# Patch stage of a vision tower: the split image parts stored as column pairs, read by TensorE 8 bytes apart

### Which function is being tuned?

```python
patches = X.reshape(B, C, 8, 28, 8, 28).transpose(0, 2, 4, 1, 3, 5).reshape(B, 64, 3 * 28 * 28)
tokens = jnp.einsum('bpi,hi->bph', patches, W) + b            # W: 128 x 2352
tokens = jnp.concatenate([cls, tokens], axis=1)
h = tokens * pos_embed[None, :, :]
h = h + attn(layernorm(h))                                    # three convolution stages over 65 tokens
h = h + ffn(layernorm(h))                                     # 16 experts, top 1
```

### Which lines change?

The view through which both splits write the rings has the four columns of a chunk as 2 pairs: for each pair all 512 tokens follow one another, and the two columns of a token lie side by side, 8 bytes together. The splits write in the order token, pair, column. TensorE reads one column of a pair for all tokens, so 4-byte elements 8 bytes apart. The same elements are read, written and multiplied in the same order as before; the waits are the same.

```diff
+JE = 2
-        x_chunk = x_raw.rearrange("p s (t j) -> p s t j", j=PATCH)
-        hi_chunk = ring_hi[:].rearrange("p r (j t) -> p r t j", j=CK)
-        lo_chunk = ring_lo[:].rearrange("p r (j t) -> p r t j", j=CK)
+        x_chunk = x_raw.rearrange("p s (t k a e) -> p s k t a e", k=NCK, a=CK // JE, e=JE)
+        hi_chunk, lo_chunk = (q[:].rearrange("p r (a t e) -> p r t a e", a=CK // JE, e=JE) for q in (ring_hi, ring_lo))
+        hi_cols, lo_cols = (q[:].rearrange("p r (a t e) -> p r a e t", a=CK // JE, e=JE) for q in (ring_hi, ring_lo))
...
-                    act.activation(hi_chunk[0:ROWS, n % 2], x_chunk[0:ROWS, u, :, k * CK:(k + 1) * CK], ACT.Copy
+                    act.activation(hi_chunk[0:ROWS, n % 2], x_chunk[0:ROWS, u, k], ACT.Copy
...
-                dve.tensor_tensor(lo_chunk[0:ROWS, r], x_chunk[0:ROWS, u, :, k * CK:(k + 1) * CK],
+                dve.tensor_tensor(lo_chunk[0:ROWS, r], x_chunk[0:ROWS, u, k],
                                   hi_chunk[0:ROWS, r].bitcast(F32), ALU.subtract).then_inc(low_parts_ready, 1)
...
-                                ins = pe.matmul(ps[:, u, :], w[:, a:a + HID], ring_hi[:, r, j * GT:(j + 1) * GT],
+                                ins = pe.matmul(ps[:, u, :], w[:, a:a + HID], hi_cols[:, r, j // JE, j % JE],
...
-                            ins = pe.matmul(ps[:, u, :], w_hi[:, a:a + HID], ring_lo[:, r, j * GT:(j + 1) * GT],
+                            ins = pe.matmul(ps[:, u, :], w_hi[:, a:a + HID], lo_cols[:, r, j // JE, j % JE],
```

More of the change, by code:

```diff
@@ L1143, in _ @@
                         act.wait_ge(low_parts_ready, n0 - 1)
-                        act.activation(hi_chunk[0:ROWS, r], x_chunk[0:ROWS, u, :, k * CK:(k + 1) * CK], ACT.Copy
+                        act.activation(hi_chunk[0:ROWS, r], x_chunk[0:ROWS, u, k], ACT.Copy
                                        ).then_inc(high_parts_ready, 1)
```

### What does the profiler show before the change?

How to read it: one execution, slowest core, us unless ns; L and a number is a source line. 1 busy time by engine, 2 the same in 40 slices (tenths; PEclk the granted TensorE clock), 3 DMA queues, 4 the chain that set the end, 5 groups by cost and what they waited for, 6 DMA issues and landing times. The chain is left out here.

```text
span 598.2 us, 7901 instructions
## 1 busy us (share of the span) xinstructions
PE 445.6 (74%) x2665; PEld 338.6 (57%) x2665; DVE 486.9 (81%) x697; ACT 380.4 (64%) x444; POOL 162.2 (27%) x197
## 2 busy tenths in 40 slices
PE   3337787777787777677666769999917879999994
PEld 3125554555555555454444449898915657766663
DVE  4439998989899989898877774345999998999997
ACT  2169998989899989894988883333214454344431
POOL 6000000000000000602043134343262556656665
PEclk9759999999999999998787659897966998999999
DMA  8979896969695969875000017888000000000001
GB/s 230 178 163 205 183 196 139 198 123 199 139 201 119 199 129 183 303 131 64 1 1 1 0 21 100 119 109 118 12 2 2 0 11 8 19 19 19 18 19 37
DMA packets 56571, 58.55 MB, mean 98 GB/s; under 512 B 6264, under 2 KB 53704, under 8 KB 56032
## 3 DMA queue, kind: packets, MB, share of 16 engines
q1 hardware_dynamic: 55600, 57.70, 49.2%
q10 hardware_dynamic: 944, 0.53, 0.3%
HBM read 55.79 MB, written 7.10 MB: 105 GB/s over the span
## 5 line engine op out<-in xcount | busy, mean ns | idle before, releaser
L1278 DVE TENSOR_TENSOR ring_lo<-arena,ring_hi 84x2048 fp32r<-84x2048 f32 x56 | 215.6, 3887 | 32.3 <-ACT ring_hi L1133 18.5
L1144 ACT ACTIVATE ring_hi<-arena 84x2048 fp32r<-84x2048 f32 x42 | 162.1, 3925 | 16.1 <-DMA arena<-in_x_dram 8.9
L1486 PE MATMUL ps<-ring_lo,w_hi 128*128 128x512 f32 x224 | 67.5, 423 | 57.9 <-DVE ring_lo L1278 57.8
L1480 PE MATMUL ps<-ring_hi,w_hi 128*128 128x512 f32 x224 | 90.8, 405 | 20.0 <-ACT ring_hi L1133 18.0
L1480 PE MATMUL ps<-ring_hi,w_lo 128*128 128x512 f32 x224 | 90.0, 402 | 0.0
L1486 PEld LDWEIGHTS ps<-ring_lo,w_hi 128*128 128x128 f32 x224 | 38.6, 191 | 86.5 <-DVE ring_lo L1278 81.0
L1579 PEld LDWEIGHTS ps<-arena 128*128 128x128 bf16 x1152 | 78.1, 173 | 2.6 <-issue 1.3
L783 DVE COPY_PREDICATED arena<-arena,ps 128x512 f32<-128x512 int32 x99 | 72.1, 734 | 7.7 <-ACT arena L614 0.7
L1579 PE MATMUL ps<-arena 128*128 128x64 bf16 x1152 | 78.3, 232 | 0.0
L1067 POOL MEMSET arena<- 64x1536 f32 x8 | 10.7, 1377 | 233.7 <-DVE ring_lo L1278 233.5
L949 PE MATMUL ps<-w_hi,ring_hi 128*128 128x512 f32 x132 | 59.8, 453 | 7.5 <-DVE arena L783 7.4
(11 more groups left out here) (176 smaller groups left out, 647.0 us busy)
## 6 DMA issues: line engine op xcount, KB each, us to landing
arena<-in_x_dram SPq DMA_DIRECT2D x192, 196.0 KB
arena<-toeplitz_copies SPq DMA_DIRECT2D x48, 192.0 KB, 7.6
toeplitz_copies<-toeplitz_rows SPq DMA_DIRECT2D x1, 4572.0 KB
out_dram<-h SPq DMA_DIRECT2D x14, 128.0 KB, 2.4
arena<-in_L_tok_W_dram SPq DMA_DIRECT2D x1, 1176.0 KB, 6.5
con<-in_constants_dram SPq DMA_DIRECT2D x1, 297.5 KB, 2.9
arena<-in_L_attn_W_proj_dram ACTq DMA_DIRECT2D x1, 256.0 KB, 6.7
arena<-in_L_attn_W_filt_dram ACTq DMA_DIRECT2D x1, 192.0 KB, 6.9
```

The source lines that it names most:

```text
L1144: act.activation(hi_chunk[0:ROWS, r], x_chunk[0:ROWS, u, :, k * CK:(k + 1) * CK], ACT.Copy).then_inc(high_parts_ready, 1)
L1278: dve.tensor_tensor(lo_chunk[0:ROWS, r], x_chunk[0:ROWS, u, :, k * CK:(k + 1) * CK], hi_chunk[0:ROWS, r].bitcast(F32), ALU.subtract).then_ ...
L1480: ins = pe.matmul(ps[:, u, :], w[:, a:a + HID], ring_hi[:, r, j * GT:(j + 1) * GT], start=(k == 0 and j == 0 and w is w_hi), stop=False)
L1486: ins = pe.matmul(ps[:, u, :], w_hi[:, a:a + HID], ring_lo[:, r, j * GT:(j + 1) * GT], start=False, stop=(k == NCK - 1 and j == CK - 1))
```

### How fast was the old version?

| what | value |
| --- | --- |
| time, median of 3 runs | 597.5 us (596.08 to 598.92) |
| span of the profiled execution | 598.2 us |
| busy in the span | PE 445.6 us (74%), DVE 486.9 us (81%), ACT 380.4 us (64%), POOL 162.2 us (27%) |
| first split starts, last split ends | 34.9 us, 274.5 us (56 chunks) |
| DVE `ring_lo` (L1278), x56 | mean 3,887 ns, idle before 32.3 us |
| ACT `ring_hi` (L1144), x42 | mean 3,925 ns, idle before 16.1 us |
| PE `ring_lo` products (L1486), x224 | idle before 57.9 us, of that 57.8 us released by DVE `ring_lo` |
| second group's loads | issued from 37.1 us; ScalarE begins on them at 64.0 us |
| image loads | 192 of 196 KB |
| expert weights | loaded once, behind the second group, 1 MB |

### Faster or slower?

The kernel now needs 11.2% more time.

The kernel takes 666.3 us after the change (median of 4 runs, 664.66 to 666.38), against 596.8 us before in the same comparison (4 runs, 596.08 to 598.92). The ratio is 1.112 (95% interval 1.108 to 1.115): slower by 69.5 us. The profiled execution has a span of 664.6 us, before it was 598.2.

A forecast was written before the change was run, and what follows sets the result against it. Image loads were to bound the patch stage: after group 0, 5 us for expert weights, six loads of 24.1 us and seven chunks at 2.8 us make 169 us instead of 210, 41 us less, so 556 us, range 543 to 580.

The forecast's parts named there:

- The splits set the pace of the kernel before: Patch stage before the change: ScalarE and VectorE busy 27.37 and 27.88 of 30 us, 4.1 to 4.3 us a chunk.
- as pairs they would take 2.3 to 2.7 us: Patch stage, writing a chunk's high or low part: 2.3 to 2.7 us for either split, no longer the limit.
- the image loads would be the limit: Patch stage: loading a group of 24 loads, 4.82 MB, takes 24.1 us, or 3.4 us a chunk, above TensorE's 2.74.
- forecast: 41: Patch stage after group 0: seven groups take 169 us where they took 210, 41 us less, and the kernel's end follows.
- TensorE would stay at 2.74 us a chunk: Patch stage matmuls: seven steps take 1.60 us, so a chunk's twelve take 2.74 us.
- the doubling: TensorE's read 8 bytes apart doubles a step: 5.5 us a chunk, about 665 us; held unlikely, chance of slower overall 0.10.
- the strongest way to the other side: TensorE's spaced read in the patch stage costs more: about 665 us if doubled, near 573 us at ratio 1.4; slower 0.10.
- 1.4 to be a ceiling: TensorE's read per column, 12 bytes apart against adjacent: at 1.4 times, 3.8 us a chunk, ending near 573 us.

### Why was the prediction wrong?

A step is the distance between the starts of two matmuls of 512 columns, a chunk is twelve such matmuls, and the splits are ScalarE's copy and VectorE's subtraction that write a chunk's high and low part. The main cause of the 69.5 us is TensorE's read of columns 8 bytes apart: at the full granted clock a step takes 0.451 us in place of 0.229 us, so a chunk takes TensorE 5.41 us, where before the splits let one through about every 4.3 us, and TensorE becomes the limit of the stage. Shown from both sides: with the pair writes kept and the read put back to adjacent columns the kernel took 560.7 us, and with the writes put back to single columns and the spaced read kept it took 668.3 us.

Point by point, the forecast being 556 us:

- *The splits set the pace of the kernel before, and as pairs they would take 2.3 to 2.7 us.* Right, or a little better: 2.29 us on VectorE and 2.12 us on ScalarE. ScalarE's copy changed only in how it writes, and went from 3.93 to 2.12 us with 8 bytes written together. VectorE also reads the high part back in the changed order, so how much of its gain is the write's is not shown.
- *Behind them the image loads would be the limit, 24.1 us a group.* Right where TensorE's read costs nothing more: with the pair writes and adjacent reads each group came 23.4 us after the last one on average, TensorE left the stage at 234.07 us, 42.9 us earlier than before (forecast: 41), and the kernel took 560.7 us. In the changed kernel it did not come to that, since 7 chunks of 5.41 us are 37.9 us a group.
- *TensorE would stay at 2.74 us a chunk.* This is the step that failed: it measured 5.41 us, since the spaced read was taken to cost TensorE nothing. The forecast named the doubling as the strongest way to the other side and gave its time, about 665 us (measured 666.3), but held it unlikely.
- *The row it was judged by.* A matmul of 384 plain float columns 12 bytes apart showed 1.4 times the duration per column of one with 512 adjacent ones, and the forecast took a closer spacing to be milder and 1.4 to be a ceiling. Both inferences fail. The cost has no such slope: 8 bytes apart, 16 bytes apart and pairs 16 bytes apart took 0.451, 0.460 and 0.451 us a step, while runs of four adjacent columns 32 bytes apart took 0.233 us, and the kernel with them 561.4 us. And the row was of another kind of matmul, on plain floats where the rings hold the rounded format `fp32r`, as the timeline of the kernel before shows:

```profile
15.96 1.13 PE L1458 MATMUL ps<-arena 128*128 128x512 f32 x2
...
17.01 1.22 PE L1459 MATMUL ps<-arena 128*64 128x384 f32 x2
```

The first pair takes 1.05 us from start to start of the next, so 1.03 ns a column with its columns adjacent. The matmuls of the patch stage take 0.229 / 512, or 0.45 ns a column: they ask for columns at more than twice the rate, so a ratio read beside the slow kind says little about the fast one. The two kinds do not even share one price. In the trace the second matmul of the 384-column pair starts 0.54 us after the first, 1.41 ns a column, while the spaced read of the patch stage takes 0.451 / 512, or 0.88 ns, which would have been hidden altogether behind 1.03. Why plain floats pay more is open; no run timed them at several spacings. For the matmuls of the patch stage the clock shows, measured, how a slow matmul hides the read. At the start of the stage the granted clock is 0.50, its lower level of 1.2 GHz, after TensorE had stood idle for 18.0 us before the change and 16.5 us after it. First the window and the timeline of the kernel before, then of the kernel after:

```profile
39.00:42.00 3.00, 2.97 (x7) 2.40 (x8) 2.92 (x1) 3.00 (x1) 0.00 (x0) 0.50 0.92 210
```

```profile
40.05 0.63 PE L1480 MATMUL ps<-ring_hi,w_hi 128*128 128x512 f32 x1
...
41.76 0.63 PE L1480 MATMUL ps<-ring_hi,w_hi 128*128 128x512 f32 x1
```

```profile
39.00:42.00 3.00, 3.00 (x8) 2.06 (x7) 2.89 (x2) 1.10 (x2) 0.00 (x0) 0.50 0.97 211
```

```profile
38.43 0.64 PE L1481 MATMUL ps<-ring_hi,w_hi 128*128 128x512 f32 x1
...
40.69 0.64 PE L1481 MATMUL ps<-ring_hi,w_lo 128*128 128x512 f32 x1
```

At 1.2 GHz the adjacent read takes 1.71 / 4 = 0.43 us a step and the spaced one 2.26 / 5 = 0.45 us, a difference of 6%. At 2.4 GHz the adjacent read halves to 0.229 us and the spaced one stays at 0.451 us. The spaced read of these matmuls thus has a price of its own, 0.88 ns a column, which the clock does not move; it doubles a matmul only where the adjacent read would take half of that.

The Trainium skill, on its page "Advanced Engine Details and Errata", section "SBUF Cachelines", says of the 16-byte lines of SBUF, the on-chip memory that holds the rings: "Need at least two hits on a cacheline to absorb SRAM access latency". By this rule columns 8 bytes apart, two to a line, would be free. For ScalarE's writes the traces agree with it (two elements side by side, 2,116 ns in place of 3,925). For TensorE's moving read the measurement decides against it: two to a line cost 0.451 us a step, whether 8 bytes apart or adjacent, and with four to a line it was 0.233 us.

### What carries over to other kernels?

A layout change moves cost between the engine that writes and the one that reads, so both need a price before the layout is chosen, and the reader's price has to come from a row of the same kind of matmul at the same granted clock. Let TensorE's moving columns (here `fp32r`, 4 bytes each) lie in adjacent runs of at least 16 bytes; the shorter runs tried here, single columns and pairs, doubled the matmul at the full clock. Read matmuls by the distance between their starts: the duration went from 0.39 to 0.63 us, 1.6 times, where the step went up by 2.0.

### What was not expected of the hardware?

- The moving read has two prices and no slope between the patterns tried: 0.45 to 0.46 us a step of 512 columns for single columns 8 or 16 bytes apart and for pairs 16 bytes apart, and 0.227 to 0.24 us for runs of 4, 16 or 512 columns. All runs of 4 began at a multiple of 16 bytes within the ring; other starts were not tried.
- The slow price does not depend on TensorE's clock: 0.45 us a step at a granted clock of 0.50 and of 1.00.
- ScalarE and VectorE took nearly the same time for a split with single-element writes, 3,925 and 3,887 ns, and gained differently by pairs, to 2,116 and 2,289 ns. VectorE's also reads the high part in that order; what sets the first pair of numbers was not tested.
